# Attention on a ring of five PSUM banks, a 384-column first group, denominators inverted on ScalarE, and a new order of every engine

## The chip, the cores and the metric

The kernel runs on 8 cores of one Trainium2 chip. Each core takes one sequence of 512 rows by 128 columns; no core talks to another. The metric is device time in microseconds of the slowest core. Below, g is a group of query blocks, i a quad of four heads, t a tile of 128 rows, and k one of the three units of rows (tile 0; tile 1; tiles 2 and 3) in which the first part runs.

## The reference

All in fp32, x is 512 x 128 per core:

```
F(z)  = sqrt((z @ cos(theta+theta_noise))^2 + (z @ sin(phi+phi_noise))^2)
x1 = x + 0.5 * F(LN(x))
y  = LN(x1)
h  = y + attention(LN(y)*g1 + b1)       16 heads of 8, rotary q and k,
                                        keys j with i-128 <= j <= i
x2 = x1 + h + (silu(n2 @ w1) * (n2 @ w3)) @ w2,   n2 = LN(h)*g2 + b2
out = x2 + 0.5 * F(LN(x2))              hidden width 352
```

## The kernel before, in words

There is no planner: each engine (SyncE, GpSimd = POOL, ScalarE = ACT, VectorE = DVE, TensorE = PE) has its own instruction list, written out by hand at the end of its function, and semaphores join them. An engine runs its list in order, so a call that waits holds everything behind it. Nearly all ScalarE instructions are issued by one helper, so L335 is the line of all of them; they are told apart by their tiles.

**Head.** ScalarE loads a table set for the sines of the two angle matrices (`sines`, needs VectorE's `angle_weights`, which needs the DMA of `angles`), copies `xc` out of PSUM, loads the set with Ln and Exp (L487), then runs `square`, the square root as Ln and Exp, and the statistics' reciprocal roots in the same way, unit by unit. VectorE makes x1, its statistics and the normed rows; TensorE transposes and projects them; `rotate`, `rope_first`, `last_heads`, `split_heads` make rotated keys and block-diagonal queries.

**Attention.** 16 query blocks of 32 rows form five groups: four blocks in group 0, three in each other (L42). For a group and a quad one PSUM bank holds the scores. `mask(g, i)` writes the mask into it by a matmul (L954 for group 0, L956 else), `score(g)` adds q times k for all four quads (L977), `maximum(g, i)` takes the row maxima on VectorE (L703), `shift(g, i)` subtracts them by a matmul (L988), `exp(g, i)` or `exp_blocks(g, i)` writes `prob[:, i]` on ScalarE, and `turn(g, i)` transposes it in 32 x 32 blocks on VectorE (L713). Six (g, i) pairs, `OFFSET`, skip the shift: their maxima go in as the bias of three smaller activations. `weigh(t, i)` multiplies by the values with a ones column (L1010), so the denominator comes out with the sums; `normalise(t)` is a reciprocal (L718) and a multiplication (L721) on VectorE. Quad i always uses bank Si, so `mask(g, i)` waits for `exp(g-1, i)`. Group 0's blocks are each laid out 128 wide though block j has only 32(j+1) keys: 512 columns. `prob` has one slot for each quad, so `exp(g, i)` waits for `turn(g-1, i)`.

**After attention**, for each tile: `attn_T`, `project_out` (L1022), `residual` (L727), `h_stats_`, `norm2`, `normed2T`, `hidden` (L1031), `clamp_up` (L740), `hidden_gate` (L1044), `weight_up` (L745), the sigmoid on ScalarE in three activations (`sigmoid_exp`, `sigmoid_ln`, `sigmoid_out`), `gate`, `project_down` (L1050), `sum_x2` (L755), then the second F: `turned_x2`, `spectral_2` (L1060), `square_2`, `power_2`, `mag2_ln`, `mag2_exp`, `x3_` (L658) and the DMA of the tile. Tile 0's MLP lies between the work of groups 3 and 4; the rest follows attention.

`keep_warm(n, bank)` (L874) is n matmuls of 512 columns whose result nobody reads. There are 29: 12 up to `turned_x(2)`, 14 between there and `mask(4, 0)`, and 3 among the last calls.

Of the kernel before, what the change touches and what calls it, by code (L numbers as in the profile page):

```python
# [9 lines left out]
BF16 = mybir.dt.bfloat16  # L10
# [34 lines left out]

LAST_GROUP = tuple(max(g for g, blocks in enumerate(GROUPS) if blocks[0] < TJ * (t + 1)) for t in range(TILES))
# [5 lines left out]
NORM1_POOL = 2  # L52

# [13 lines left out]
def build(nc, x, angles, qkv, tables, late, out):  # L67
    ctx = ExitStack()
    with ctx:
# [11 lines left out]
        first_mask = sb("first_mask", [P, 4, P], BF16)  # L81
# [60 lines left out]
        SCORE_BANK = (S0, S1, S2, S3)  # L142
# [10 lines left out]
        CHAIN_BANK = (OUT_BANK, TURN_BANK, Y, S0)  # L153
        GATE_BANK = (X, X, S1, S3)
# [23 lines left out]
        def qk(name):  # L178
# [6 lines left out]
        scores, max_done, shifted, exp_done, turned, weighed, den_done, attn_done = (  # L185
            sem(n) for n in ("scores", "max_done", "shifted", "exp_done", "turned", "weighed", "den_done", "attn_done"))
# [23 lines left out]
        def layout(g):  # L210

            return GROUPS[g], (P if g == 0 else WIN)
# [24 lines left out]
        def _(pool):  # L237
# [17 lines left out]
            for j in range(3):  # L255
                g.memset(first_mask[:, j, 0:P - BQ * (j + 1)], NEG)
            g.tensor_copy(first_mask[:, :, P - BQ:P],
                          corner[:, 1:2, :].to_broadcast([P, 4, BQ])).then_inc(first_made, 1)
# [51 lines left out]
            ones_columns()  # L310
            power(1)
            power(2)
            norm1(2)
            rope_both()
            residual_input(0)
            rope_one(0)
            rope_one(1)
            residual_input(1)
            residual_input(2)
            residual_sum(0)  # L320
            norm2(0)
            residual_input(3)
            norm2(1)
            gate(0)
            gate(1)
            power_2(0)
            residual_sum(1)
            residual_sum(2)
            residual_sum(3)
# [3 lines left out]
        def _(act):  # L333
# [19 lines left out]

            def centred_x():
                act.wait_ge(xc_mm, 1)
                activation(xc[:], XC_BANK[:, 0:P], ACT.Copy).then_inc(xc_out, 1)
# [52 lines left out]
            def exp(g, i):  # L409
                act.wait_ge(shifted, handed_back(g, i))  # L410
                if g > 0:
                    act.wait_ge(turned, QUADS * (g - 1) + i + 1)
                blocks, cs = layout(g)
                n = len(blocks) * cs
                activation(prob[:, i, 0:n], SCORE_BANK[i][:, 0:n], ACT.Exp).then_inc(exp_done, 1)

            def exp_blocks(g, i):
                act.wait_ge(max_done, QUADS * g + i + 1)
                act.wait_ge(turned, QUADS * (g - 1) + i + 1)
                blocks, cs = layout(g)  # L420
                for m in range(len(blocks)):
                    part = slice(m * cs, (m + 1) * cs)
                    ins = activation(prob[:, i, part], SCORE_BANK[i][:, part], ACT.Exp, bias=nmax_offset[:, g, i, m:m + 1])
# [60 lines left out]
            turned_x(0)  # L484
            sines()
            centred_x()
            act.preload_act_table_set("natural_log_exp_and_others")  # L487
            act.wait_ge(consts_dve, 5)
            turned_x(1)
            square()  # L490
            x_ln(0)
            x_ln(1)
# [4 lines left out]
            turned_x(2)  # L497
            square(1)
            yn_ln(0)
            x_exp(1)  # L500
# [5 lines left out]
            y_ln(0)  # L506
            x_ln(2)
            mag_ln(2)
            yn_ln(1)
            y_exp(0)  # L510
# [3 lines left out]
            x_exp(2)  # L514
            split_heads(0, 1)
            split_heads(0, 2)
            normedT(1)
            y_ln(1)
            yn_ln(2)
            y_exp(1)  # L520
            yn_exp(2)
            y_ln(2)
# [4 lines left out]
            exp(0, 3)  # L527
# [3 lines left out]
            spread_values(0, 0)  # L531
            split_heads(1, 3)
            spread_values(0, 1)
            spread_values(0, 2)
            spread_values(0, 3)
            y_exp(2)
# [5 lines left out]
            exp(1, 2)  # L542
            exp(1, 3)
            split_heads(2, 3)
            spread_values(1, 0)
            attn_T(0)
# [3 lines left out]
            exp(2, 3)  # L550
            spread_values(1, 1)
            spread_values(1, 2)
            h_ln(0)
            h_exp(0)
            spread_values(1, 3)
            exp_blocks(3, 0)
            normed2T(0)
            attn_T(1)
            exp(3, 1)
            exp_blocks(3, 2)  # L560
            exp(3, 3)
            sigmoid_exp(0)
            sigmoid_ln(0)
            h_ln(1)
            h_exp(1)
            exp_blocks(4, 0)
            sigmoid_out(0)
            normed2T(1)
            attn_T(2)
            exp(4, 1)  # L570
            exp_blocks(4, 2)
            exp(4, 3)
            h_ln(2)
            h_exp(2)
            sigmoid_exp(1)
            sigmoid_ln(1)
            attn_T(3)
            normed2T(2)
            turned_x2(0)
            sigmoid_out(1)  # L580
            h_ln(3)
            h_exp(3)
            x2_ln(0)
            square_2(0)
            sigmoid_exp(2)
            normed2T(3)
            sigmoid_ln(2)
            sigmoid_out(2)
            mag2_ln(0)
            x2_exp(0)  # L590
            turned_x2(1)
            sigmoid_exp(3)
            sigmoid_ln(3)
            sigmoid_out(3)
            x2_ln(1)
            mag2_exp(0)
            x2_exp(1)
            square_2(1)
            turned_x2(2)
            x2_ln(2)  # L600
            mag2_ln(1)
            square_2(2)
# [634 lines left out]
```

## Time and profile before

| | us |
|---|---|
| median of 3 runs (66.03 to 66.22) | 66.20 |
| profiled execution, its own time | 66.22 |
| its span on the slowest core (core 5; others 63.8 to 64.3) | 64.4 |
| busy: PE / DVE / ACT / POOL | 53.3 / 48.8 / 47.4 / 17.6 |

The span runs from the first to the last instruction of a core; 1.8 us of the time lie around it. Start times below are us from the span's start. A row of the timeline gives the length of one instruction (or of a run of several), which overlaps the next one's start by its latency; what an instruction costs its engine is the distance from one start to the next.

### The profile page before, as it was taken

What the parts mean: (1) busy time and instruction counts of PE and PEld (TensorE: products, weight loads), DVE (VectorE), ACT (ScalarE), POOL (GpSimd) and SP (SyncE); (2) the same over time, 40 slices, a digit from 0 to 9 for tenths busy, and PEclk for the clock granted to TensorE, in tenths of its full rate; (3) what the DMA queues carried; (4) which work ended last, traced back from release to release, by engine and by line L of the source; (5) the groups of instructions that cost most, each with busy time, mean ns of one, the idle gap of its engine ahead of it and who ended that gap; (6) DMA issues with size and microseconds to landing.
All of it is one profiled execution on the core that took longest, in us unless ns stands there. A gap on an engine that the chain in (4) does not pass through costs nothing.

```text
span 64.4 us, 2463 instructions; the slowest of 8 cores (63.8 to 64.4 us)
## 1 busy us (share of the span) xinstructions
PE 53.3 (83%) x1023; PEld 37.5 (58%) x1023; DVE 48.8 (76%) x132; ACT 47.4 (74%) x141; POOL 17.6 (27%) x38
## 2 busy tenths in 40 slices
PE   0899948697999999999889898939999999799400
PEld 0335625273874865757357785839689799645100
DVE  1239029599899899995999999988997965985640
ACT  2513997989458999680998688683929889997940
POOL 5700162400368059300022600220600078002000
PEclk9999999999999999999999999999999999999998
DMA  0477597100000000000000000000000000000121
GB/s 0 141 192 147 116 313 313 64 0 0 15 5 0 0 0 10 0 10 0 0 0 0 10 0 0 10 0 10 0 10 0 0 10 0 0 0 0 44 76 44
DMA packets 1722, 2.48 MB, mean 39 GB/s; under 512 B 176, under 2 KB 1200, under 8 KB 1712
## 3 DMA queue, kind: packets, MB, share of 16 engines
q1 hardware_dynamic: 1568, 2.07, 11.5%
q10 hardware_dynamic: 144, 0.26, 1.1%
q8 instruction: 8, 0.13, 0.8%
q14 instruction: 2, 0.02, 0.1%
HBM read 2.07 MB, written 0.26 MB: 36 GB/s over the span
## 4 chain that ended last, share of the span: by engine, by line
PE 48%; DVE 19%; ACT 17%; issue 6%; DMA 5%; DVEq 0%
PE ps L1010 9%; PE ps L977 8%; DMA raw<-angles 5%; PE ps L988 5%; PE ps L1050 5%; PE ps L924 5%; DVE nmax L703 5%; ACT mag L335 4%; DVE nmax_offset L703 3%; PE ps L1031 3%; DVE prob_T L713 3%; PE ps L1044 2%; PE ps L937 2%; ACT sq L335 2%; PE ps L956 2%
## 5 line engine op out<-in xcount | busy, mean ns | idle before, releaser
L713 DVE STREAM_TRANSPOSE prob_T<-prob 128x480 f32<-128x480 f32 (+1 forms) x20 | 12.5, 659 | 0.1
L874 PE MATMUL ps<-ident_b 128*128 128x512 bf16 x29 | 10.7, 446 | 1.9 <-POOL ident_b L243 1.9
L335 ACT ACTIVATE prob<-ps 128x480 f32<-128x480 f32 (+1 forms) x14 | 8.1, 580 | 2.3 <-PE ps L988 2.1
L703 DVE TENSOR_REDUCE nmax<-ps 128x3 fp32r<-128x480 f32 (+1 forms) x14 | 8.8, 654 | 0.4 <-PE ps L977 0.3
L1010 PE MATMUL ps<-v_heads,prob_T 128*32 128x36 f32 x560 | 7.4, 202 | 1.0 <-issue 1.0
L1010 PEld LDWEIGHTS ps<-v_heads,prob_T 128*32 128x32 f32 x560 | 6.3, 110 | 3.0 <-issue 1.9
L988 PE MATMUL ps<-nmax,ident_r 128*128 128x480 f32 (+1 forms) x14 | 6.5, 464 | 0.7 <-DVE nmax L703 0.5
L335 ACT ACTIVATE prob<-ps,nmax_offset 128x160 f32<-128x160 f32 x18 | 5.8, 396 | 1.5 <-DVE nmax_offset L703 1.5
L335 ACT ACTIVATE ln_var<-mv,const_col 128x1 f32<-128x1 f32 (+1 forms) x17 | 4.7, 290 | 2.5 <-DVE mv L628 2.4
L977 PE MATMUL ps<-rope,q_heads 32*128 32x160 f32 (+4 forms) x128 | 5.6, 304 | 0.5 <-ACT q_heads L335 0.5
L874 PEld LDWEIGHTS ps<-ident_b 128*128 128x128 bf16 x29 | 3.1, 112 | 4.2 <-POOL ident_b L243 1.9
L977 PEld LDWEIGHTS ps<-rope,q_heads 32*128 32x128 f32 x128 | 4.4, 185 | 1.6 <-DVE rope L692 0.6
L924 PE MATMUL ps<-n1T,qkv_sb 128*128 128x128 f32 (+1 forms) x24 | 4.6, 324 | 0.3 <-ACT n1T L335 0.3
L703 DVE TENSOR_REDUCE nmax_offset<-ps 128x3 f32<-128x480 f32 x6 | 3.9, 644 | 0.7 <-PE ps L977 0.6
L335 ACT ACTIVATE q_heads<-rope,qkv_sb 128x128 f32<-128x128 f32 (+1 forms) x11 | 4.3, 444 | 0.0
L924 PEld LDWEIGHTS ps<-n1T,qkv_sb 128*128 128x128 f32 x24 | 3.5, 190 | 1.4 <-ACT n1T L335 1.0
L304 POOL TENSOR_TENSOR gated<-weighted,sig 128x384 f32<-128x384 f32 x2 | 2.0, 996 | 8.2 <-ACT sig L335 5.1
L988 PEld LDWEIGHTS ps<-nmax,ident_r 128*128 128x128 f32 x14 | 2.7, 193 | 2.2 <-DVE nmax L703 1.6
L1050 PE MATMUL ps<-late_sb,gated 128*128 128x128 f32 x24 | 3.6, 288 | 0.4 <-DVE gated L750 0.3
L1050 PEld LDWEIGHTS ps<-late_sb,gated 128*128 128x128 f32 x24 | 3.0, 193 | 1.1 <-DVE gated L750 1.0
L956 PE MATMUL ps<-corner,ident_b 128*128 128x192 bf16 x16 | 3.3, 251 | 0.4 <-ACT prob L335 0.2
L335 ACT ACTIVATE v_heads<-ps,qkv_sb 128x256 f32<-128x256 f32 x8 | 3.6, 501 | 0.0
(99 smaller groups left out, 112.9 us busy)
## 6 DMA issues: line engine op xcount, KB each, us to landing
late_sb<-late SPq DMA_DIRECT2D x1, 640.0 KB, 6.9
cos_sin<-tables SPq DMA_DIRECT2D x1, 512.0 KB, 5.7
qkv_sb<-qkv SPq DMA_DIRECT2D x1, 358.0 KB, 3.8
raw<-angles ACTq DMA_DIRECT2D x1, 256.0 KB, 3.5
out<-x SPq DMA_DIRECT2D x4, 64.0 KB, 1.6
xt<-x SPq DMA_DIRECT2D x2, 64.0 KB, 3.1
xt<-x SPq DMA_DIRECT2D x1, 128.0 KB, 3.7
```

The costliest lines, as they stand in the source:

```text
L304: g.tensor_tensor(gated[:, t], weighted[:, t], sig[:, t], ALU.mult).then_inc(gated_pool, 1)
L335: return nc.scalar.activation(*a, **k)
L703: v.tensor_reduce((nmax_offset if (g, i) in OFFSET else nmax)[:, g, i, 0:n], SCORE_BANK[i][:, 0:n * cs].rearrange("p (j c) -> p j c", c=cs ...
L713: v.transpose(dst, src).then_inc(turned, 1)
L874: mm(bank.rearrange("p (b n) -> p b n", b=4), ident_b[:, :], ident_b[:].unsqueeze(1).to_broadcast([P, 4, P]), start=True, stop=True)
L924: ins = mm(PROJ_BANK[k][i][:, at + m * n:at + (m + 1) * n], weights, n1T[:, cols(k)], start=True, stop=True)
L956: mm(corners(bank, n), ident_b[:, :], corner[:].unsqueeze(1).to_broadcast([P, n, 2, BQ]), start=True, stop=True, skip_group_check=True)
L977: ins = mm(SCORE_BANK[i][:, (m + 1) * cs - keys:(m + 1) * cs], q_heads[part, j].rearrange("p c n -> p (c n)"), rope[part, 1, low:low + key ...
L988: mm(SCORE_BANK[i][:, 0:n * cs].rearrange("p (j c) -> p j c", c=cs), ident_r[:, :], nmax[:, g, i, 0:n].unsqueeze(2).to_broadcast([P, n, cs ...
L1010: ins = mm(CHAIN_BANK[t][part, VC * i:VC * (i + 1)], prob_T[:, i, at:at + BQ], v_heads[:, key, i, :], start=(key == max(j - TJ, 0)), stop= ...
L1031: ins = mm(CHAIN_BANK[t][:, c * P:(c + 1) * P], w1[:, c * P:(c + 1) * P], n2T[:, tile_cols(t)], start=True, stop=True)
L1050: ins = mm(CHAIN_BANK[t][:, 0:P], gated[:, t, c * P:(c + 1) * P], w2[:, c * P:(c + 1) * P], start=(c == 0), stop=(c == CHUNKS - 1))
```

## The change

The scores go round five banks: the four of before and `OUT_BANK`, with (g, i) on bank (4g + i) mod 5, so a mask waits for the exponential that is five places earlier in the ring and not four. `CHAIN_BANK` and `GATE_BANK` move accordingly. Group 0 is laid out in 64 + 64 + 128 + 128 = 384 columns; its maxima and its shifts are two instructions each for a quad. For tiles 0 to 2 the reciprocal of the denominators is Ln and Exp on ScalarE. `xc` is copied out by VectorE instead of ScalarE. 16 of the 29 `keep_warm` matmuls go: the three behind `mask(0, 3)`, all others in the attention part but one, and the three at the end. All five lists are reordered (SyncE's is not). The core of the diff:

```diff
+FIRST_ENDS = (64, 128, 256, 384)
+ACT_SUMS = 3
-        SCORE_BANK = (S0, S1, S2, S3)
+        RING = (S0, S1, S2, S3, OUT_BANK)
+        def score_bank(g, i):
+            return RING[(QUADS * g + i) % len(RING)]
-        CHAIN_BANK = (OUT_BANK, TURN_BANK, Y, S0)
-        GATE_BANK = (X, X, S1, S3)
+        CHAIN_BANK = (X, TURN_BANK, Y, S1)
+        GATE_BANK = (S0, S0, S2, S3)
+        def even_parts(g):
+            if g == 0:
+                return (0, 2, FIRST_ENDS[0], 0), (2, 2, P, FIRST_ENDS[1])
+            return (0, len(GROUPS[g]), WIN, 0),
...
+            def den_ln(t):
+                act.wait_ge(weighed, QUADS * (t + 1))
+                oT = CHAIN_BANK[t][:, 0:HEADS * (HD + 1)].rearrange("p (h e) -> p h e", h=HEADS)
+                activation(rden[:, t], oT[:, :, HD], ACT.Ln).then_inc(den_lns, 1)
+            def den_exp(t):
+                act.wait_ge(den_lns, t + 1)
+                activation(rden[:, t], rden[:, t], ACT.Exp, scale=-1.0).then_inc(den_act, 1)
...
             def maximum(g, i):
+                for m, n, cs, at in even_parts(g):
+                    src = score_bank(g, i)[:, at:at + n * cs].rearrange("p (j c) -> p j c", c=cs)
+                    ins = v.tensor_reduce((nmax_offset if (g, i) in OFFSET else nmax)[:, g, i, m:m + n], src, AX, ALU.max, negate=True)
+                ins.then_inc(max_done, 1)
             def turn(g, i):
+                n = layout(g)[1][-1]
+                v.transpose(prob_T[:, i, at:at + n], prob[:, i, 0:n]).then_inc(turned, 1)
             def normalise(t):
-                v.reciprocal(rden[:, t], oT[:, :, HD]).then_inc(den_done, 1)
+                if t < ACT_SUMS:
+                    dve.wait_ge(den_act, t + 1)
+                else:
+                    v.reciprocal(rden[:, t], oT[:, :, HD]).then_inc(den_dve, 1)
...
             def mask(g, i):
-                if g > 0:
-                    pe.wait_ge(exp_done, QUADS * (g - 1) + i + 1)
+                user = QUADS * g + i - len(RING)
+                if user == -1:
+                    pe.wait_ge(rot_out[0], 1)
+                if user >= 0:
+                    pe.wait_ge(exp_done, user + 1)
```

The lists after the change, where the text below speaks of them (calls from left to right; ";" between places that matter, "..." where calls are left out):

```
ScalarE head   turned_x(0) turned_x(1) sines | table load | square x_ln(0) x_exp(0) mag_ln(0)
               centred_weights mag_exp(0) turned_x(2) x_ln(1) square(1) x_exp(1) yn_ln(0) ...
VectorE head   angle_weights centred_x x_stats(0) power x_stats(1) x1(0) ...
TensorE head   ... project(0,0) mask(0,0..1) project(0,1) mask(0,2..3) normedT(1) score(0)
               project(1,0) project(1,1) shift(0,0) mask(1,0) shift(0,1) shift(0,2) mask(1,1)
               normedT(2) shift(0,3) mask(1,2..3) project(2,0) score(1) mask(2,0) project(2,1) ...
ScalarE        ... exp(1,0..2) split_heads(2,3) spread_values(0,0..3) y_ln(2) exp(1,3) ...
VectorE        ... rotate(2,0) turn(0,3) maximum(1,0..2) rotate(2,1) maximum(1,3) turn(1,0..2)
   attention   maximum(2,0..3) turn(1,3) turn(2,0..1) normalise(0) turn(2,2) maximum(3,0..2)
               turn(2,3) maximum(3,3) turn(3,0..1) residual(0) normalise(1) h_stats(0)
               maximum(4,0) turn(3,2) maximum(4,1) turn(3,3) maximum(4,2) residual(1)
               maximum(4,3) h_stats(1) turn(4,0) normalise(2) turn(4,1..3) ; residual(2)
               clamp_up(0) h_stats(2) normalise(3) norm2(2) weight_up(0) clamp_up(1) ...
ScalarE tail   exp(4,3) attn_T(2) normed2T(1) ; sigmoid_exp(0) ... all four sigmoids, then
               square_2(0) x2_ln(0) ... with turned_x2(0) alone ahead of sigmoid_ln(3)
TensorE tail   hidden_gate(0) attn_T(2) weigh(3,0) ... hidden(1) ... project_out(3)
               hidden_gate(1) hidden(2) project_down(0) normed2T(3) hidden_gate(2) hidden(3)
               project_down(1) turned_x2(0) hidden_gate(3) spectral_2(0) project_down(2)
               turned_x2(1) project_down(3) turned_x2(2) spectral_2(1) turned_x2(3)
               spectral_2(2) spectral_2(3)
```

So `clamp_up(0)`, `weight_up(0)` and the three sigmoid activations of tile 0, which stood ahead of `turn(4, 3)` and of `exp(4, 1)` in their lists, now stand behind `turn(4, 3)` and `exp(4, 3)`; `normalise(0)`, which stood ahead of `maximum(2, 0)`, stands behind `turn(2, 1)`. GpSimd's list puts `residual_input(0)` ahead of `norm1(2)`, `ones_columns` behind the rotations, and both `norm2` ahead of `residual_sum(0)`.

## Rows read from the trace of the kernel before

**Rows 1.** The page: busy time by engine, the chain by engine.

```profile
PE 53.3 (83%) x1023; PEld 37.5 (58%) x1023; DVE 48.8 (76%) x132; ACT 47.4 (74%) x141; POOL 17.6 (27%) x38
...
PE 48%; DVE 19%; ACT 17%; issue 6%; DMA 5%; DVEq 0%
```

**Rows 2.** Four stretches, core 5: length, busy of each engine, granted clock, DMA.

```profile
16.80:26.28 9.48, 9.28 (x223) 6.76 (x221) 9.13 (x15) 8.17 (x23) 6.09 (x8) 1.00 0.02 5
26.28:32.37 6.09, 5.79 (x90) 3.45 (x83) 5.32 (x12) 3.76 (x11) 0.00 (x0) 1.00 0.01 3
32.37:47.79 15.42, 13.70 (x460) 10.86 (x464) 14.70 (x34) 11.66 (x35) 3.81 (x5) 1.00 0.01 3
47.79:64.40 16.61, 12.03 (x189) 9.38 (x188) 10.75 (x36) 12.38 (x40) 3.14 (x6) 0.99 0.06 18
```

**Rows 3.** Timeline, head: start, length, instruction, idle before.

```profile
5.33 0.42 DVE L642 SCALAR_TENSOR_TENSOR ang<-whole,turns 128x256 f32<-128x256 f32 x1
...
5.79 0.42 ACT L335 ACTIVATE spec_w<-ang 128x256 f32<-128x256 f32 x1 [1.04 <-DVE ang L642]
...
6.39 1.28 ACT L487 ACT_TABLE_LOAD   x1
...
7.69 0.28 ACT L335 ACTIVATE xT<-ps 128x128 f32<-128x128 f32 x1
...
7.86 0.38 ACT L335 ACTIVATE sq<-ps 128x256 f32<-128x256 f32 x1
```

**Rows 4.** Timeline of VectorE, attention.

```profile
16.80 1.89 DVE L703 TENSOR_REDUCE nmax<-ps 128x4 fp32r<-128x512 f32 x3 [0.28 <-PE ps L977]
...
30.02 0.66 DVE L703 TENSOR_REDUCE nmax_offset<-ps 128x3 f32<-128x480 f32 x1 [0.64 <-PE ps L977]
...
43.73 0.26 DVE L718 RECIPROCAL rden<-ps 128x16 f32<-128x16 f32 x1 [0.47 <-PE ps L1010]
44.02 0.29 DVE L721 TENSOR_TENSOR attn<-ps,rden 128x128 f32<-128x128 f32 x1
...
46.08 1.79 DVE L713 STREAM_TRANSPOSE prob_T<-prob 128x480 f32<-128x480 f32 x3
```

**Rows 5.** Groups by line and shape: count, busy us, mean ns.

```profile
L713 DVE STREAM_TRANSPOSE prob_T<-prob 128x480 f32<-128x480 f32 x16 | 9.9, 653 | 0.1
L713 DVE STREAM_TRANSPOSE prob_T<-prob 128x512 f32<-128x512 f32 x4 | 2.6, 686 | 0.0
L703 DVE TENSOR_REDUCE nmax<-ps 128x4 fp32r<-128x512 f32 x4 | 2.6, 683 | 0.3 <-PE ps L977 0.3
L740 DVE TENSOR_SCALAR up<-ps 128x384 f32<-128x384 f32 x4 | 2.2, 545 | 0.1
```

**Rows 6.** Timeline of TensorE, first groups.

```profile
15.64 1.17 PE L977 MATMUL ps<-rope,q_heads 32*128 32x32 f32 x32 [0.45 <-ACT q_heads L335]
...
20.86 1.13 PE L924 MATMUL ps<-n1T,qkv_sb 128*128 128x256 f32 x4
...
22.90 1.10 PE L977 MATMUL ps<-rope,q_heads 32*128 32x160 f32 x24
```

**Rows 7.** Timeline, second half: tile 0's sigmoid, and the end.

```profile
39.85 0.52 ACT L335 ACTIVATE sig<-up 128x384 f32<-128x384 f32 x1
40.40 0.62 ACT L335 ACTIVATE sig<-sig,const_col 128x384 f32<-128x384 f32 x1
...
56.40 0.52 ACT L335 ACTIVATE sig<-sig 128x384 f32<-128x384 f32 x1
...
61.61 0.31 ACT L335 ACTIVATE mag<-mag 128x128 f32<-128x128 f32 x1
...
62.02 0.35 DVE L658 SCALAR_TENSOR_TENSOR x<-mag,rstd,x 128x128 f32<-128x128 f32 x1 [0.37 <-ACT mag L335]
```

**Rows 8.** The filler matmuls: durations min/median/max; and core 0's last stretch.

```profile
L874 PE MATMUL ps<-ident_b x29: 379/379/634, 1.9 to 59.2; 128*128 128x512 bf16 x29
...
56.00:64.00 8.00, 3.95 (x21) 2.17 (x19) 4.10 (x14) 5.22 (x20) 0.45 (x1) 0.90 0.11 33
```

More of the change, by code:

```diff
@@ L419, in exp_blocks @@
                 act.wait_ge(turned, QUADS * (g - 1) + i + 1)
[L420 to L423, printed above, removed]
+                for m in range(len(GROUPS[g])):
+                    part = slice(m * WIN, (m + 1) * WIN)
+                    ins = activation(prob[:, i, part], score_bank(g, i)[:, part], ACT.Exp, bias=nmax_offset[:, g, i, m:m + 1])
                 ins.then_inc(exp_done, 1)
@@ L556, in _ @@
-            exp_blocks(3, 0)
+            attn_T(1)
+            exp(3, 3)
+            exp_blocks(4, 0)
             normed2T(0)
[L558 to L563, printed above, removed]
+            exp(4, 1)
+            exp_blocks(4, 2)
+            den_ln(2)
+            den_exp(2)
             h_ln(1)
             h_exp(1)
-            exp_blocks(4, 0)
-            sigmoid_out(0)
+            exp(4, 3)
@@ L568, in _ @@
+            attn_T(2)
             normed2T(1)
[L569 to L572, printed above, removed]
+            sigmoid_exp(0)
             h_ln(2)
             h_exp(2)
+            sigmoid_ln(0)
+            attn_T(3)
+            sigmoid_out(0)
+            normed2T(2)
             sigmoid_exp(1)
[L576 to L580, printed above, removed]
             h_ln(3)
             h_exp(3)
-            x2_ln(0)
@@ L779, in _ @@
             rope_first(0)
+            norm1(1)
             rotate(0, 1)
-            norm1(1)
+            last_heads(3)
             rope_first(1)
-            last_heads()
             x1_(2)
@@ L803, in _ @@
             turn(1, 2)
-            turn(1, 3)
-            normalise(0)
             maximum(2, 0)
@@ L1087, in _ @@
             project(1, 0)
+            project(1, 1)
+            shift(0, 0)
+            mask(1, 0)
+            shift(0, 1)
+            shift(0, 2)
+            mask(1, 1)
+            normedT(2)
+            shift(0, 3)
+            mask(1, 2)
+            mask(1, 3)
+            project(2, 0)
+            score(1)
+            mask(2, 0)
+            project(2, 1)
+            shift(1, 0)
+            shift(1, 1)
+            shift(1, 2)
             values(0)
-            shift(0, 0)
-            project(1, 1)
@@ L1091, in _ @@
-            shift(0, 1)
             values(1)
-            shift(0, 2)
-            normedT(2)
-            mask(1, 0)
-            shift(0, 3)
-            mask(1, 1)
-            mask(1, 2)
-            project(2, 0)
-            mask(1, 3)
-            project(2, 1)
-            score(1)
-            values(2)
-            shift(1, 0)
-            keep_warm(1, OUT_BANK)
-            shift(1, 1)
-            weigh(0, 0)
-            weigh(0, 1)
-            mask(2, 0)
-            shift(1, 2)
@@ L1111, in _ @@
-            weigh(0, 2)
-            shift(1, 3)
-            weigh(0, 3)
             mask(2, 1)
             mask(2, 2)
-            keep_warm(2, X)
             mask(2, 3)
-            keep_warm(1, X)
             score(2)
-            keep_warm(1, X)
+            keep_warm(1, TURN_BANK)
+            shift(1, 3)
+            weigh(0, 0)
+            mask(3, 0)
+            weigh(0, 1)
+            shift(2, 1)
+            weigh(0, 2)
+            values(2)
+            weigh(0, 3)
+            mask(3, 1)
```

326 lines of the change are left out of this document (157 added, 169 removed).

## The prediction

> **What bounds the kernel now.** I read the busy shares first, then the chain of waits, then the timelines. The shares name no single engine: TensorE 83%, VectorE 76%, ScalarE 74% of the span [rows 1]. The chain is 48% TensorE, but much of that is TensorE being last in a ring of handovers. Cut into stretches the picture is clearer [rows 2]. From the first score maximum (16.80) to the last `turn` (its run of three starts at 46.08 and lasts 1.79, minus the overlap of the latency: 47.79), VectorE is busy 9.13 + 5.32 + 14.70 = 29.15 of 30.99 us. It is the bound there, with 1.84 us idle, of which 0.64 before the maxima of group 2 and 0.47 before the third reciprocal [rows 4]. TensorE is busy 28.8 us in the same stretch, but 14 filler matmuls lie in or just ahead of it. After 47.79 nobody is full: ScalarE 12.38, TensorE 12.03, VectorE 10.75 of 16.61; that stretch is a chain of small dependent steps in which ScalarE comes nearest to a bound. The head up to 16.80 is a chain from the angles' DMA through ScalarE.
>
> **The head.** Before, ScalarE runs sines (5.79), `xc` (its start 6.12 is 0.33 later), table load (6.39, 1.28 long), `xT` of unit 1 (7.69, costs 0.17) and `square` at 7.86 [rows 3]. After, `xc` is VectorE's and `xT` of unit 1 goes into ScalarE's idle 1.04 us ahead of the sines, so the load can start at 6.12 and end at 7.40, and `square` starts at 7.42: 0.44 earlier. VectorE is free after 5.75 (it starts its last angle step at 5.33) and has no work due before `square`; the matmul on `xc` must end by 7.42 and would near 7.1, so the load hides it. From `square` on, Ln, Exp, statistics and transposes follow one another as before and keep the 0.44. Then `norm1(1)` and `last_heads` swap places, `x_exp(2)` no longer stands between the three `split_heads`, and three fillers and 2 x 0.1 us of mask columns go from TensorE ahead of `score(0)`: I take another 0.25. `score(0)` then starts near 14.95 in place of 15.64 [rows 6] and the first maximum near 16.1: **-0.7**. Bounds: 0.3 (only part of the 0.44 arrives) and 1.1.
>
> **The attention stretch.** VectorE's work, taken from its 29.15: four turns of 384 columns in place of 512. The 480 and 512 forms differ by 33 ns for 32 columns [rows 5], so 128 columns are worth 0.13 each, **-0.53**. Four maxima lose the same 128 columns (0.13 to 0.16 each) but are two instructions: by the 683 ns row, 512 columns at 1.04 ns are 0.53 and the rest, 0.15, is fixed, of which 0.10 shows from start to start. So -0.03 each, **-0.1**; bounds -0.5 (the second costs nothing) and +0.1. Three reciprocals, 43.73 to 44.02 start to start and 0.25 in the others: **-0.83**. Three pieces only move behind the last turn: `clamp_up(0)` and `weight_up(0)` at 0.47 each, `residual(2)` 0.2: **-1.13** here, back in the tail. Sum 29.15 - 2.59 = 26.55 busy.
>
> A rule speaks against the split maxima. The Trainium skill, "VectorE: DVE Perf Modes", section on the TRN2 errata, says that VectorE and ScalarE instructions with an SBUF source run slower than specified by a fixed cost per instruction. The maxima read PSUM; if the same held in full, the saving of columns would be eaten and the sum would be 0.1 us worse, inside the bounds above.
>
> What becomes of the 1.84 idle I worked out by walking the four lists in order with start-to-start costs (maximum 0.57, turn 0.59, exponential 0.46, in three blocks 0.87, `score` 1.05, `shift` 0.40, `weigh` 0.40 to 0.50). The walk in its fixed points: `score(0)` ends 16.1; `project(1, 0..1)` end 16.9; shifts of group 0 at 16.9, 17.35, 17.7; `normedT(2)` at 18.25 in place of 19.57, since nothing of `values` stands before it; `project(2, 0)` 19.2 in place of 20.86; `score(1)` no longer waits behind `project(2, 1)` and starts at 20.35 when the four `split_heads` are done, in place of 22.90 [rows 6]. VectorE: maxima of group 1 from 21.4 to 24.3, turns (1,0..2) to 26.1. Group 2's scores need `roped_pool` of the second key projection (`rotate(2, 1)` ends 23.7, GpSimd 0.75) and start 24.9, end 25.95: ready just as VectorE comes, and the 0.64 idle goes. Maxima of group 2 end at 28.35, `turn(1, 3)` at 28.9, `turn(2, 1)` 30.1. `score(3)` runs 30.0 to 31.1, VectorE asks for it at 31.0; `score(4)` 34.65 to 35.7, asked for at 35.9. The denominators' Ln and Exp cost ScalarE about 0.4 each time, the second of a pair starting behind the first's latency; they lie in its free time (it is busy 23.6 of 31.0 [rows 2]). They are due 29.9 against 30.4, 35.4 against 35.3 and 40.35 against 40.8, so one of three is late, by 0.1 to 0.2. So about 0.4 of idle is left. The stretch is then 26.55 + 0.4 = 26.95, from 16.1 to **43.05** in place of 47.79: -4.74, of which -1.13 is deferred work.
>
> The fifth bank is part of how the masks get ahead of the scores. It removes no work: it lets `mask(g, i)` run one exponential sooner. In my walk it matters for `mask(4, 3)`, which waits for `exp_blocks(3, 2)` (34.2) and not for `exp(3, 3)` (37.1, since `shift(3, 3)` is queued behind `score(4)`): with four banks this order would lock up, so the ring is what permits the order rather than a saving of its own. The single `prob` slot remains.
>
> **Fillers.** Of the 16, those in the attention stretch cost TensorE 0.22 each from start to start. Where TensorE waits behind VectorE they cost nothing; their removal is in the walk and is not added.
>
> **The tail.** Before, 47.79 to 64.40 is 16.6 us. After, it takes in tile 0's sigmoid (0.55 + 0.56 start to start [rows 7], and the last 0.45: 1.5), one n2T (0.36) and VectorE's 1.13. Walking it: `clamp_up(0)` ends 43.5 (in the fixed points of this part turn(4, 3) is at 42.8; the 0.25 is added at the end), sigmoid 0 runs 43.5 to 45.7 with statistics and `attn_T(3)` between its steps, sigmoid 1 46.1 to 47.9, n2T of tile 3 waits for TensorE until 48.25, sigmoid 2 48.6 to 50.15, sigmoid 3 50.35 to 52.15 (before: the last at 56.40 + 0.52 = 56.9). Then `gate(3)` 52.75, `project_down(3)` 53.1 to 54.0, `sum_x2(3)` 54.3, `turned_x2(3)` 54.9, `spectral_2(3)` 55.8; ScalarE has 5.2 us of squares, Ln and Exp still to do behind the last sigmoid, is held about 0.65 by TensorE, and ends its last Exp near 58.0 in place of 61.92. `x3_(3)` and the last DMA follow as before: 62.02 to 64.40 is 2.4. That is 60.4, plus the 0.25: **60.65**. The tail is 17.6 long in place of 16.6, 1.0 more for 1.9 us of added ScalarE work, since the rest of it fills idle time.
>
> **The sum.** 64.4 - 0.7 (head) - 4.04 (the rest of the 4.74) + 1.0 (tail) = 60.66. A walk at this grain drops waits of 0.02 to 0.1 at some thirty handovers that no longer have a queue in front of them; I add 0.3, giving a span of 61.0. With the 1.8 around the span, 62.8; the profiled time before is 66.22, the median 66.20, so no correction. **Forecast: 62.8 us**, own range 61.8 to 63.8.
>
> **Rivals.**
>
> *The lists don't mesh, and only removed work counts.* Then VectorE keeps its 1.84 idle, the head gives 0.7, VectorE's removed work 2.59, and the tail is ScalarE's and grows by the whole 1.5 + 0.36: 66.2 - 0.7 - 2.6 + 1.9 = 64.8, with a spread of 63.8 to 65.9. For it: three places where my walk has a score or a denominator due within 0.15 us of when VectorE wants it, and `exp(1, 3)` and `exp(2, 3)` stand behind four and three large copies. Against it: `score(1)` being 2.5 us earlier is large and simple.
>
> *TensorE's clock falls.* The slower side. The granted clock is 1.00 in all attention stretches [rows 2], 2.4 GHz; on core 0 it is 0.90 in the last 8 us, after TensorE had gone nearly idle [rows 8]. At the low level of 1.2 GHz a filler lasts 634 ns in place of 379 [rows 8], and spacing doubles. With the fillers gone, if the level is lost during the tail, its some 12 us of TensorE work double, about half of them on the chain: 62.8 + 6 = 69. It decides from 3.4 us of chain matmuls at the low level. Against: TensorE's real work is 53.3 - 16 x 0.22 = 49.8 us in a span of 61, still 82%; in my walk the longest pause of TensorE between `score(0)` and `spectral_2(3)` is about 0.5 us, and the tail is denser than before.
>
> The Trainium skill, "TensorE: Matmul & The Clock Gate", Part 1, says that the throttled state is the default and that activity releases it; that is why fewer fillers could cost, and the rows agree in that the level was lost only where the work ended.
>
> *No net change.* The mid-section gains about 2, and a mistake of order in the tail (four sigmoids ahead of every `square_2`) gives it back: within 0.3% (0.2 us, about what a measurement of this kernel can tell from no change).
>
> *More than forecast.* Idle in the tail shrinks too: 61 to 61.8.
>
> **How the numbers follow.** Forecast 0.62, no mesh 0.18, clock 0.08, no change 0.05, better 0.07. Faster 0.62 + 0.18 + 0.07 = 0.87, same 0.05, slower 0.08. The range 61.2 to 65.2 holds the forecast, most of the first rival and of the last.
>
> **What would show each step.** The second table load starts at 6.1 and `square` at 7.4; the first maximum at 16.1; `score(1)` at 20.4; VectorE at least 98% busy from the first maximum to the last turn, which ends near 43; one of three multiplications of `normalise` waits for ScalarE; the last sigmoid ends near 52.4 and the last Exp near 58.3; TensorE's clock at 1.00 until then. The prediction is wrong if the last turn ends after 45, or if the tail takes more than 19 us.

## The result, and the profile after

| | before | after |
|---|---|---|
| median, us | 66.15 (66.03 to 66.22, 4 runs) | 65.64 (64.85 to 66.81, 4 runs) |
| profiled execution, its own time | 66.22 | 65.76 |
| its span, slowest core | 64.4 | 63.9 |
| spans of the eight cores | 63.8 to 64.4 | 61.4 to 63.9 |

The ratio is 0.988, with a 95% interval of 0.984 to 0.991: 1.2% faster, 0.8 us by the ratio (0.6 to 1.0), 0.5 by the medians. The ratio leaves out the execution of 66.81 us, in which core 2 alone took 65.0 us at a mean granted clock of 0.959. Forecast were 62.8 us, 3.4 us faster, and the range of 61.2 to 65.2 does not reach 65.64. The sign was right and the size wrong.

The first thing to look at is the list of cores. Before, eight cores lay within 0.6 us; after, within 2.5, and the slowest alone sets the time.

```profile
core 0: 61.8 us, clock 0.988
core 1: 63.8 us, clock 1.000
...
core 5: 63.9 us, clock 1.000
core 6: 61.4 us, clock 0.986
```

The page of the profile of after, core 5 (busy us, share and count of instructions by engine; the instruction queue: packets, MB, share; then the chain by engine). Against [rows 1] "issue" rose from 6% to 9% of the chain. Keep the second line in mind: eight packets with 0.13 MB of instructions in them, 16 KB each; the page of before has the same eight.

```profile
PE 50.8 (80%) x1011; PEld 37.5 (59%) x1011; DVE 47.2 (74%) x134; ACT 47.1 (74%) x146; POOL 17.5 (27%) x38
...
q8 instruction: 8, 0.13, 1.0%
...
PE 41%; ACT 32%; issue 9%; DVE 8%; POOL 5%; ACTq 0%; POOLq 0%; DVEq 0%
```

The timeline of core 5 after, ScalarE and VectorE (start, length, instruction, idle before it and what ended it):

```profile
6.14 1.28 ACT L510 ACT_TABLE_LOAD   x1
...
7.51 0.38 ACT L355 ACTIVATE sq<-ps 128x256 f32<-128x256 f32 x1
...
16.20 1.68 DVE L735 TENSOR_REDUCE nmax<-ps 128x2 fp32r<-128x128 f32 x6
...
20.86 0.69 DVE L713 TENSOR_TENSOR rot<-ps,cos_sin 128x512 f32<-128x512 f32 x1 [0.45 <-PE ps L957]
...
32.01 0.29 DVE L753 TENSOR_TENSOR attn<-ps,rden 128x128 f32<-128x128 f32 x1 [1.27 <-ACT rden L355]
...
37.87 0.29 DVE L753 TENSOR_TENSOR attn<-ps,rden 128x128 f32<-128x128 f32 x1 [0.56 <-ACT rden L355]
...
43.79 0.29 DVE L753 TENSOR_TENSOR attn<-ps,rden 128x128 f32<-128x128 f32 x1 [0.68 <-ACT rden L355]
43.99 1.79 DVE L742 STREAM_TRANSPOSE prob_T<-prob 128x480 f32<-128x480 f32 x3
...
55.35 0.52 ACT L355 ACTIVATE sig<-sig 128x384 f32<-128x384 f32 x1
...
61.03 0.31 ACT L355 ACTIVATE mag<-mag 128x128 f32<-128x128 f32 x1
```

And its two stretches, to be held against [rows 2] (length, busy of PE, PEld, DVE, ACT, POOL, granted clock, DMA):

```profile
16.20:45.73 29.53, 25.73 (x741) 19.35 (x739) 26.24 (x56) 22.30 (x68) 8.35 (x13) 1.00 0.02 4
45.73:63.90 18.17, 13.33 (x200) 10.95 (x199) 11.77 (x39) 13.57 (x44) 4.79 (x8) 1.00 0.06 16
```

The head on this core came as forecast. In the attention stretch VectorE's work shrank to 26.24 us (26.55 was forecast), yet it is idle for 3.3 us of 29.53, not 0.4: 2.5 us of it ahead of the three multiplications of `normalise`, 0.45 ahead of `rotate(2, 0)`. All three multiplications name ScalarE's `rden` as what they waited for. One line further back stands TensorE, and there is the reading that decides this case. TensorE of core 5, in order: the first two of after, the row below of before.

```profile
30.86 0.28 PE L970 MATMUL ps<-qkv_sb,n1T 128*32 128x32 f32 x10 [1.10 <-issue]
...
42.70 0.51 PE L1043 MATMUL ps<-v_heads,prob_T 128*32 128x36 f32 x34 [1.16 <-issue]
```

```profile
43.03 0.67 PE L1010 MATMUL ps<-v_heads,prob_T 128*32 128x36 f32 x49 [0.97 <-issue]
```

"<-issue" says that nothing which the profile shows was waited for. Both pauses of after lie inside one call, among small matmuls that need nothing new. Core 6, with a span of 61.4 us, ran the same call of `values(2)` with no gap and paused 0.36 us at the second place; its last `turn` ended at 43.4, where 43.05 was forecast, with VectorE idle for 1.29 us before that and not for 3.29. TensorE's rows of core 6, and its attention stretch in the columns of above:

```profile
28.87 0.76 PE L970 MATMUL ps<-qkv_sb,n1T 128*32 128x32 f32 x58
...
40.36 0.51 PE L1043 MATMUL ps<-v_heads,prob_T 128*32 128x36 f32 x34 [0.36 <-issue]
...
15.97:43.40 27.43, 25.26 (x741) 19.12 (x739) 26.14 (x56) 22.22 (x68) 8.38 (x13) 1.00 0.02 4
```

### The profile page after: what moved, and what is told of

Read it like the earlier page. It is cut to its first block, busy times and chain, and to the rows that moved or that the text cites. A ratio compares the mean times of both kernels' runs of the same rounds, so it can differ in the third digit from the quotient of the medians.

```text
span 63.9 us, 2449 instructions; the slowest of 8 cores (61.4 to 63.9 us)
## 1 busy us (share of the span) xinstructions
PE 50.8 (80%) x1011; PEld 37.5 (59%) x1011; DVE 47.2 (74%) x134; ACT 47.1 (74%) x146; POOL 17.5 (27%) x38
## 2 busy tenths in 40 slices
DMA packets 1722, 2.48 MB, mean 39 GB/s; under 512 B 176, under 2 KB 1200, under 8 KB 1712
## 4 chain that ended last, share of the span: by engine, by line
PE 41%; ACT 32%; issue 9%; DVE 8%; POOL 5%; ACTq 0%; POOLq 0%; DVEq 0%
PE ps L1043 9%; ACT sig L355 7%; PE ps L907 5%; PE ps L1022 5%; PE ps L1011 5%; ACT mag L355 5%; PE ps L957 3%; ACT sq L355 3%; ACT ln_var L355 3%; ACT rstd L355 3%; ACT q_heads L355 3%; ACT prob L355 3%; PE ps L1064 3%; PE ps L912 3%; PE ps L991 2%
## 5 line engine op out<-in xcount | busy, mean ns | idle before, releaser
L742 DVE STREAM_TRANSPOSE prob_T<-prob 128x480 f32<-128x480 f32 (+1 forms) x20 | 11.9, 629 | 0.0
L1043 PE MATMUL ps<-v_heads,prob_T 128*32 128x36 f32 x560 | 8.5, 202 | 1.2 <-issue 1.2
L735 DVE TENSOR_REDUCE nmax<-ps 128x3 fp32r<-128x480 f32 (+2 forms) x18 | 8.5, 510 | 0.1
L355 ACT ACTIVATE prob<-ps 128x480 f32<-128x480 f32 (+1 forms) x14 | 7.4, 546 | 1.5 <-PE ps L1022 1.3
L907 PE MATMUL ps<-ident_b 128*128 128x512 bf16 x13 | 5.8, 535 | 1.9 <-POOL ident_b L259 1.9
L1022 PE MATMUL ps<-nmax,ident_r 128*128 128x480 f32 (+2 forms) x18 | 6.6, 407 | 0.4
L309 POOL TENSOR_SCALAR y<-x,mv,rstd 128x128 f32<-128x128 f32 x4 | 3.2, 795 | 11.7 <-ACT rstd L355 11.7
L355 ACT ACTIVATE xT<-ps 128x128 f32<-128x128 f32 (+1 forms) x7 | 2.0, 282 | 2.8 <-PE ps L912 2.8
L314 POOL TENSOR_SCALAR n<-h,mv,rstd 128x128 f32<-128x128 f32 x2 | 1.6, 794 | 7.7 <-ACT rstd L355 7.7
L1064 PE MATMUL ps<-n2T,late_sb 128*128 128x128 f32 x24 | 3.6, 288 | 0.0
```

The lines of the kernel that those rows point to most:

```text
L309: g.tensor_scalar(y[:, t], x1[:, t], mv[:, 1, t, 0:1], rstd[:, 1, t:t + 1], ALU.subtract, ALU.mult).then_inc(y_ready, 1)
L355: return nc.scalar.activation(*a, **k)
L735: ins = v.tensor_reduce((nmax_offset if (g, i) in OFFSET else nmax)[:, g, i, m:m + n], src, AX, ALU.max, negate=True)
L742: v.transpose(prob_T[:, i, at:at + n], prob[:, i, 0:n]).then_inc(turned, 1)
L907: mm(bank.rearrange("p (b n) -> p b n", b=4), ident_b[:, :], ident_b[:].unsqueeze(1).to_broadcast([P, 4, P]), start=True, stop=True)
L1022: ins = mm(dst, ident_r[:, :], nmax[:, g, i, m:m + n].unsqueeze(2).to_broadcast([P, n, cs]), start=False, stop=True, skip_group_check=True)
```

## The experiments

**Where the pauses lie.** I counted the instructions in TensorE's list (matmuls, weight loads, semaphore instructions) up to each pause on every core. Every pause comes right behind instruction 698 + 256k. Before: only 1466, on all eight cores, 0.70 to 1.07 us. After: 698 on cores 1, 3 and 5 (0.88, 0.89 and 1.10), 1466 on all eight (0.36 to 1.43), 1722 on core 4 (0.24). The DMA records of the instruction queue show when a new piece comes: on core 5 after, pieces start at 28.00 and 40.04 and take 1.33 and 1.31 us; TensorE goes on at 30.86 and 42.70, 1.53 and 1.35 us after they landed. Core 6: 38.07 + 0.92, on again at 40.36. The same holds for all fourteen traces of this case, eight cores each: of 112 pauses over 0.2 us that name "issue", every one lies at such a border and ends 1.25 to 1.60 us after the piece for that border landed (the first piece goes with 442, and each further one with the next border). At the 600 borders without such a pause TensorE never goes on sooner than 1.22 us after the landing.

Theory A follows: instructions come to TensorE in pieces of 256; where small matmuls use up what is left of a piece faster than the next is brought, TensorE stands still. A matmul with its load is two instructions, and `weigh` runs 40 matmuls and 40 loads in 0.50 us, so 256 of them in 1.6 us. The Trainium skill, "Runtime: NRT & Kernel Launch", section on instruction fetch mechanics, says that an engine's instructions are refilled in blocks of 16 KiB, 256 instructions, the next fetched while the current one runs, and that crossing a border is mostly hidden. The packets and the spacing of the pauses agree with the size; the 0.36 to 1.43 us do not agree with "mostly hidden" for a stretch of small matmuls. The rivals: the pause belongs to the instruction at which it stands, the gain is lost to TensorE's amount of work (C), or to the denominators on ScalarE (D).

**Shift the count by 98.** The seven wide fillers in the head between `turned_x(0)` and `spectral(1)` as 56 small ones:

```diff
-            keep_warm(2, S3)        # and 1, 1, 2, 1 further down
+            tick(2, S3)             # the same
+            def tick(n, bank):
+                for _ in range(8 * n):
+                    mm(bank[0:BQ, 0:BQ], ident_b[:, 0:BQ], ident_b[:, 0:BQ], start=True, stop=True)
```

> The changed kernel with the seven 512-column fillers between turned_x(0) and spectral(1) each replaced by eight 32-column ones: 49 more matmuls, so 98 more TensorE instructions (matmul and weight load), in about the same 1.5 us. Theory A (the issue pauses lie at block borders of TensorE's instruction stream, 256 apart): they stay at instruction 698 + 256 k counted from the start, so they move 98 instructions back in the program. The long pause leaves the middle of weigh(2, 2) and comes about where TensorE waits for normed2T(0) anyway, the one in values(2) moves into weigh(0, 1) or vanishes; span of the slowest core 62.0 to 63.5. Theory B (something at that place in the program: a bank, an operand, a semaphore): the pauses stay inside weigh(2, 2) and values(2), now at instructions 796 and 1564, with the span as in the changed kernel, 63.2 to 63.9.

69.19 us against 66.36 of before, ratio 1.043 (1.035 to 1.050). The pauses left their old places on all cores and stand at 1210 and 1978, on all eight cores, in other calls of `weigh`. 1210 is 698 + 512 of the new count: in after's own count those calls are 98 earlier. On core 0:

```profile
39.55 0.39 PE L1047 MATMUL ps<-v_heads,prob_T 128*32 128x36 f32 x20 [1.31 <-issue]
```

So the border is counted, not tied to an instruction. But A's hope that the shift would bring a faster kernel fell too: the new borders lie where matmuls are denser, and the pauses are 0.78 to 1.87 us each. Spans are 64.1 to 67.0, and not for the pauses alone, since the edit also took the wide fillers out of the head. On cores 0, 2 and 6 TensorE's record of the full clock begins only at 13.4 to 14.6, against 4.8 to 6.3 on the others, and their first maximum starts at 18.9 to 19.1 against 16.2 to 16.6, some 2.6 us later. The same six matmuls of the head on core 0 and on core 7:

```profile
10.95 2.74 PE L942 MATMUL ps<-spec_c,xT 128*128 128x256 f32 x6
...
9.04 1.56 PE L942 MATMUL ps<-spec_c,xT 128*128 128x256 f32 x6
```

Cores 1 and 4 fell to clock 0.50 for a while behind the second border. The three cores that kept their clock, 3, 5 and 7, took 64.1 to 64.8 us.

**`values(2)` earlier**, so that the first border falls elsewhere:

```diff
             values(1)
+            values(2)
             mask(2, 1)
...
             weigh(0, 2)
-            values(2)
```

> The changed kernel with values(2) moved from behind weigh(0, 2) to behind values(1): the same instructions, but the 248 small ones of weigh(0, 1..3) and values(2) no longer stand in one run. Theory A (a block of 256 small instructions is used up faster than the next one comes): the pause near 30 us goes on all cores, the one near 42 stays; score(2) starts up to 0.4 later, and the slowest core gains 0.5 to 1.2 against the changed kernel. Theory C (the forecast was missed by the handovers of the order, not by pauses): score(2) being 0.4 later costs 0.3 to 0.5 and nothing comes back.

65.31 us, ratio 0.983 (0.976 to 0.990). No core pauses at 698 any more; at 1466 they pause for 0.33 to 1.43 as before, and the spans are 62.1 to 63.6. A pause can be placed, one at a time. The time itself doesn't show the 0.5 to 1.2 us that A gave: the interval holds the changed kernel's ratio of 0.988 too.

**Half the instructions of `weigh`.** A float32 matmul is two instructions, in bfloat16 it is one (`weigh` has 560 matmuls in the trace of after and 280 in this kernel's):

```diff
-        prob = sb("prob", [P, QUADS, 4 * P])     # and prob_T, v_heads
+        prob = sb("prob", [P, QUADS, 4 * P], BF16)
```

> The changed kernel with probabilities, their transpose and the values in bf16: the 280 matmuls of weigh are one pass each in place of two, so 560 fewer of some 2,040 TensorE instructions; the precision of that product is changed. Theory A: both pauses are gone on all eight cores, all cores agree within 0.5 us, and the span is at most 61.0, less by what shorter weigh and turn bring (up to 2 us more). Theory C: the cores lose no pauses but the denominators are still waited for, and the span stays above 62.5.

62.45 us, ratio 0.944 (0.939 to 0.948), with less precision in the probabilities and values. The group of `weigh` on core 2, to be read against the one of after with 560 matmuls, 8.5 us and 1.2 of idle "<-issue":

```profile
L1043 PE MATMUL ps<-v_heads,prob_T 128*32 128x36 bf16 x280 | 4.3, 181 | 0.1
```

The longest pause of any core is 0.46 us and the spans are 59.8 to 60.9: closer together, if not within the 0.5 us that A gave. Its time is near the one forecast for the change, but the edit also takes 4 us of TensorE's work away, so alone it does not part A from C. The same edit in the kernel **before** does:

> The kernel before with probabilities, their transpose and the values in bf16, as in e1_bf16 (560 fewer TensorE instructions; the precision of that product is changed). Theory A: the change is worth some 3.4 us where nobody pauses for instructions, so this kernel is 3 to 4 us above e1_bf16 (65.5 to 66.4) and its pause near 42 us, 0.7 to 1.1 on every core, is gone. Theory C (the new lists mesh badly and the change is worth 1 us whatever TensorE's instructions do): 63.0 to 64.0.

64.77 us, ratio 0.979 (0.975 to 0.983), no pauses, spans 62.3 to 62.9. It lies between A's and C's bounds, so neither came out as it was put. By the ratios before gains 1.4 us from this edit and after 2.9. The 1.5 between them is about what the slowest core of after had paused longer than that of before: 2.26 against 0.97 us. With hardly a pause left in either kernel, the change is worth 64.77 - 62.45 = 2.3 us, the same by the ratios, and not the 0.8 of the float32 pair. What shorter products of `weigh` give each kernel by themselves is in these numbers and wasn't parted from the pauses.

**The denominators back on VectorE.**

```diff
-ACT_SUMS = 3
+ACT_SUMS = 0
-            den_ln(0)               # and den_exp, for tiles 0 to 2
```

> The changed kernel with all four reciprocals on VectorE (no Ln and Exp of the sums on ScalarE). The prediction's step (each reciprocal moved saves VectorE 0.25 to 0.29 in a stretch where it is the bound): 0.6 to 0.9 us slower than the changed kernel. Rival D (VectorE waits for ScalarE's denominators 0.56 to 1.27 us three times on core 5, so the path TensorE to Ln to Exp to VectorE is longer than the reciprocal in place): within 0.3 us of the changed kernel, or faster, and the three waits before the multiplications are gone or shorter by 0.3.

65.14 us, ratio 0.984 (0.978 to 0.989): not slower than after. On core 5 nothing waits at `normalise(0)` now, and the last `turn` ends near 44.6:

```profile
30.83 0.26 DVE L744 RECIPROCAL rden<-ps 128x16 f32<-128x16 f32 x1
31.13 0.29 DVE L747 TENSOR_TENSOR attn<-ps,rden 128x128 f32<-128x128 f32 x1
...
32.44 0.66 DVE L729 TENSOR_REDUCE nmax_offset<-ps 128x3 f32<-128x480 f32 x1 [0.44 <-PE ps L1005]
```

In after the 0.83 us taken off VectorE are thus paid back by waits. I read it so, though no run parts it further: the sums come from TensorE, and whatever is late there goes through two ScalarE latencies before VectorE can go on. Whether ScalarE's form is worth something when nobody pauses is asked of the bfloat16 kernels, below.

**The fillers of before.** The 17 fillers behind `mask(0, 3)` taken out of before's list, nothing else:

```diff
-            keep_warm(3, TURN_BANK)
             normedT(1)
...
-            keep_warm(1, OUT_BANK)     # and all further ones
```

> The kernel before with its fillers behind mask(0, 3) taken out (17 matmuls of 512 columns, 34 of its 2,068 TensorE instructions), nothing else. The prediction's step (fillers cost nothing where TensorE waits for VectorE): -0.3 to 0. Rival E (TensorE's list is the path there, a filler costs its 0.22): 0.5 to 1.5 us faster than before. The prediction's clock rival: slower, with a granted clock under 0.95 ahead of the last 5 us.

67.73 us; runs scatter from 65.67 to 68.34 and give no ratio. In the profile five cores keep their clock and take 63.4 to 63.9, about 0.5 less than in before (over all four executions, cores at full clock: 63.5 against 63.9). Three do not. Core 2, 66.2 us (columns as in the stretches above, the last but two is the granted clock):

```profile
10.00:17.00 7.00, 5.08 (x54) 3.34 (x52) 5.69 (x23) 6.24 (x25) 1.29 (x3) 1.00 0.07 27
17.20:20.40 3.20, 3.20 (x71) 2.55 (x71) 2.23 (x4) 1.19 (x2) 1.55 (x3) 0.50 0.01 3
...
27.00:34.00 7.00, 5.23 (x117) 3.40 (x108) 6.42 (x14) 4.90 (x13) 0.83 (x2) 1.00 0.00 0
34.20:37.40 3.20, 3.20 (x78) 2.49 (x82) 2.00 (x6) 1.93 (x6) 1.53 (x2) 0.50 0.02 5
```

The level falls to 1.2 GHz behind stretches in which TensorE was busy 5.08 and 5.23 of 7.00 us; on core 2 of before the same two windows hold 5.69 and 6.58, and the clock stays. But cores 1, 3, 5 and 6 of this kernel were busy 5.09 to 5.11 in both and kept their level, so what decides between the cores is open. The Trainium skill, "TensorE: Matmul & The Clock Gate", Part 1, says that the throttled state is the default and activity releases it; the trace agrees in that the level held in before, where these windows were fuller. So the fillers cost about 0.5 us and bought the clock, in this order of work: three of its four executions had cores that lost it, and none of the 22 executions of before whose cores are on record did.

**The changed functions with before's lists** (ring, 384 columns, `xc` on VectorE; reciprocals on VectorE; no fillers behind `normedT(1)`):

```diff
-ACT_SUMS = 3
+ACT_SUMS = 0
-            (the changed lists of all engines)
+            (the lists of before)
```

> The changed kernel's functions (five banks, 384 columns, xc copied by VectorE, reciprocals all on VectorE) run by the lists of before, without the fillers behind mask(0, 3). By the prediction most of the gain is idle time that the new lists remove: this kernel keeps group 0's 0.6 us and loses the rest, 0.5 to 1.0 below e2_before_nofill. Rival: the banks bring their own gain, the masks no longer waiting for the exponential four places back, 1.5 or more below e2_before_nofill.

67.74 us, ratio 1.020 (1.012 to 1.029). The clock fell on five cores, at 16.5 to 24 or 32.6 to 36. The untouched cores 1, 2 and 3 have spans of 63.5, 63.1 and 62.9, against 63.4 to 63.9 of the kernel just above; over all executions the cores at full clock take 63.1 against 63.5. So the functions alone give some 0.4 us, where 0.5 to 1.0 was expected, and part of it is a shorter pause at 1466 (0.61 and 0.63 us on cores 2 and 3, against some 0.82 there). The rest of the change's gain is, by this difference, in the new order. That order also mostly holds the clock without the 16 fillers, though not always: in one of the first four executions of the changed kernel a core was at 0.959, and in one of four each with `values(2)` early and with 512 columns (below) a core was at 0.96.

**384 columns or 512 in group 0**, beside the changed kernel once more:

```diff
-FIRST_ENDS = (64, 128, 256, 384)
+FIRST_ENDS = (128, 256, 384, 512)
-                return (0, 2, FIRST_ENDS[0], 0), (2, 2, P, FIRST_ENDS[1])
+                return (0, 4, P, 0),
```

> The changed kernel with the first group laid out in 512 columns again, one maximum and one shift for a quad (8 fewer VectorE and TensorE instructions in all). The prediction's step: 0.53 for the turns and 0.1 for the maxima, so 0.6 us slower than e3_after_again, with the last turn 0.6 later. Rival: group 0 is not VectorE-bound, since VectorE waits for project(2, 0) there (0.45 us idle in the changed kernel), and only 0.1 to 0.3 is lost.

> The changed kernel, unaltered, once more beside the others. In its first profile the span of a core was 61.0 plus 1.26 times the sum of TensorE's issue pauses in it (0.36 to 2.31 us). Theory A: the same line within 0.3 us on all eight cores, with pauses again only behind instruction 698 and 1466 (+256 k), though on other cores than before. If the spread of the cores has another cause (die, DMA, clock), the sums don't order the spans.

65.11 us, ratio 0.984 (0.981 to 0.987), and 65.12 us, ratio 0.985 (0.982 to 0.988): no difference, less even than the 0.1 to 0.3 of the rival. The narrower layout saves VectorE the work that was forecast and more (a `turn` of 384 columns takes 550 ns, of 512 took 686 [rows 5]; the split maxima start every 0.53 us for a quad, the whole ones every 0.60), but most of the saving ends in the 0.45 us that VectorE waits for `project(2, 0)` ahead of `rotate(2, 0)`, and with 512 columns that wait is gone. In the second run of the changed kernel the pauses stand at the same two borders again, but the first now on cores 0, 1, 2 and 7: the place is fixed by the program, the core is not.

**Both repairs in float32**: `values(2)` early and reciprocals on VectorE.

> e1_values and e1_dve_recip together: values(2) behind values(1) and all reciprocals on VectorE, in fp32 like the kernel before. Theory A: no pause at 698, the one at 1466 stays (0.3 to 1.4), spans 61.8 to 63.3, and 0.3 to 1.0 us faster than e3_after_again. If the two edits only gained by chance alignments, it is the same as e3_after_again.

64.73 us, ratio 0.979 (0.976 to 0.982), spans 61.8 to 63.0. It has the lowest median of the float32 kernels, 1.3 us under before. Its interval overlaps those of the two kernels whose edits it joins, so it isn't shown that it beats both.

**The fastest that I could think of**: bfloat16, reciprocals on VectorE, and `rope` and `q_heads` in FP32R, which takes instructions from `score` as well.

> e1_bf16 with the four reciprocals on VectorE, and rotated keys and queries in float32r, so that each score matmul is one pass in place of two (64 fewer matmuls and 64 fewer weight loads). Theory A: few pauses are left to win, each score stretch is up to 0.5 us shorter and VectorE waits less for group 3: 0.5 to 1.5 below e1_bf16's 62.45, no pauses over 0.3. If VectorE is the bound throughout: within 0.3 of e1_bf16.

63.68 us, ratio 0.962 (0.957 to 0.966): 1.2 us slower than the plain bfloat16 kernel. The stretches of core 0 tell why; first this kernel, then the plain one:

```profile
15.00:34.50 19.50, 16.37 (x352) 10.87 (x352) 18.94 (x45) 16.64 (x50) 7.01 (x9) 1.00 0.01 3
35.00:41.50 6.50, 5.67 (x106) 4.45 (x106) 6.24 (x17) 4.58 (x15) 0.79 (x1) 0.50 0.01 3
```

```profile
15.00:34.50 19.50, 17.67 (x404) 12.59 (x404) 18.81 (x43) 16.69 (x51) 7.02 (x9) 1.00 0.01 3
35.00:41.50 6.50, 5.91 (x125) 4.53 (x124) 6.38 (x18) 4.94 (x19) 0.81 (x2) 1.00 0.01 3
```

With 1.3 us less work on TensorE ahead of it, the clock was at 0.50 from 34.8 to 41.6 on core 0, and in some stretch between 32.3 and 44.6 on each of the others. Theory G: work taken from an engine that wasn't the bound cost it its clock. To part the clock from the reciprocals I ran bfloat16 with reciprocals on VectorE alone:

> e1_bf16 with the four reciprocals on VectorE, without e2_bf16_best's float32r scores. Theory G (e2_bf16_best lost by TensorE's clock, which fell to 1.2 GHz in the middle on all cores): the clock holds, and it is within 0.3 us of e1_bf16 or up to 0.5 better, 62.0 to 62.6. If the reciprocals were what cost e2_bf16_best its 1.2 us, it comes out near 63.7.

62.99 us, ratio 0.954 (0.952 to 0.955), spans 60.3 to 61.2, the clock holds on all cores of all four executions; that is above the 62.0 to 62.6 of theory G and under its rival's 63.7. So the FP32R edit alone loses the clock; that it does so by its smaller work is argued. By the ratios this edit, with its shorter scores and the fall of the clock together, cost 0.5 of the 1.2 us, and the reciprocals 0.6 (0.2 to 1.0 by the intervals' ends): where nobody pauses and VectorE is the bound, taking three of them off it is worth most of the 0.83 that I had counted.

**What a pause costs.** Over the eight cores of the changed kernel I set each core's span against the sum of its pauses (0.36 to 2.31 us): span = 61.0 + 1.26 x pauses, correlation 0.99. In the second run of it: 61.7 + 0.96 x pauses (0.86), where the first line was to hold within 0.3 us and its cores lie up to 0.75 above it; before: 63.0 + 1.19 x pauses (0.77). Eight cores that run one program differ mostly by what they paused. In the kernel with small fillers the three cores that kept their clock lie on the first line too (2.96, 3.15 and 2.65 us of pauses, 64.8, 64.8 and 64.1), and the five that lost it lie 1.4 to 2.8 us above. By these lines the two kernels without pauses would stand at about 63.0 and 61.0 to 61.7, an estimate of 1.3 to 2.0 us for the change, somewhat under the 2.3 of the bfloat16 pair. It is a fit over cores, not a run without pauses.

## Why the prediction was wrong

*The head* was right in its times on core 5: table load at 6.14 (6.1), `square` at 7.51 (7.4), the first maximum at 16.20 (16.1). The gain of 0.7 was counted from core 5 of before, whose first maximum was the latest of the eight; over all cores it moved from 16.56 to 16.17 in the mean, 0.4 us, near the lower bound of 0.3.

*VectorE's work* was right in sum, 26.24 us against 26.55, and wrong in worth. The 384 columns, **-0.53** and **-0.1**, gave nothing in time, since VectorE then waits for `project(2, 0)`: the walk started it at 19.2, it started at 19.69, and the walk had no wait for it. The split maxima were worth -0.27 (0.53 against 0.60 us a quad), so the second instruction didn't eat the saving. The reciprocals, **-0.83**, gave nothing in float32 and about 0.6 in bfloat16: the denominators were to be late once by 0.1 to 0.2, and were late on core 5 by 1.27, 0.56 and 0.68. The 0.56 stands on all eight cores, and on core 6 it is the only one of the three, so it is the true size of the misfit of ScalarE's Ln and Exp; the rest are pauses of TensorE. The walk had the right one of the three late, and too little.

*The idle that is left*, **0.4**, is the step that failed. It was 3.3 us on core 5, where TensorE paused 2.26 us, and 1.3 on core 6, where it paused 0.36. The walk gave `weigh` 0.40 to 0.50 us for every call, the cost of one without a pause, although before has one with 0.97 us of "<-issue" in the middle of `weigh(2, 2)`. The prediction says nothing of that gap, and so left out a term that the change could not remove: a border every 256 instructions, wherever it falls. This counts twice: the forecast took away a pause that stayed at 1466, about 0.9 us, and it knew nothing of the one that came at 698. The last `turn` ended at 45.73 in place of 43.05, and the text named 45 as its own bound for being wrong. The span of core 6, 61.4 us, is within 0.4 of the 61.0 that was forecast for all.

*One time for eight cores.* Before paused on all cores by about the same, so its slowest core was like the others. After pauses on some cores at 698, and the metric takes the worst of eight. The rival "the lists don't mesh" gave 64.8, the nearest in time, with a spread of 63.8 to 65.9 that holds the result, but by luck, for its mechanism is another; on core 6 the lists did mesh, within 0.4 us of the walk, and `score(1)` began at 20.85 on core 5 against 20.35.

*The tail*, 17.6, was 18.17 on core 5: x3 at 61.45, the last sigmoid 3.5 us later than forecast, of which 2.7 came from the attention stretch. The DMAs did as before.

*The clock*, 8% for a fall, held in both profiled executions of the changed kernel; in one of its eight executions one core was at 0.959. The step "fillers cost nothing where TensorE waits" was half wrong: on the cores at full clock the kernel before lost 0.5 us to them. But the rival was nearer than it looked: the same cut in before's order, small fillers in place of wide ones in the head, and 1.3 us less work in the bfloat16 kernel all lost the clock.

*Still open:* why the first border costs three or four cores a pause and the others none. On cores 1, 3 and 5 the new piece started at 28.0, after TensorE had waited for `exp(1, 3)`; on the others at 26.2 to 26.7, when fewer instructions had been used. What starts the fetch was not tested, nor what decides on which cores the clock falls.

## What to carry to other kernels

Look at "<-issue" gaps inside runs of small matmuls and count TensorE's instructions up to them: if the distances are multiples of 256, the gap belongs to the count, stays when the work around it shrinks, and costs about its own length (0.96 to 1.26 times it by the fits). One instruction in place of two for each matmul, with the shorter work that came with it, helped more here than any reordering; moving a call away from the border removed one pause. And before taking work or fillers from an engine that is not the bound, see how busy it stays: its clock is part of what it was doing.

## What the hardware showed that I had not expected

- At a pause TensorE goes on 1.25 to 1.6 us after its piece of instructions has landed, and the fetch itself takes 0.9 to 1.5 us: 2.2 to 2.9 us from a fetch's start. In after 95 to 189 instructions were left when a fetch that led to a pause started; used up sooner than that, they leave TensorE standing, for 0.2 to 1.87 us in these traces, always at a multiple of 256 from each other.
- The same program pauses at the first border on cores 1, 3 and 5 in one execution and on 0, 1, 2 and 7 in another, with spans from 61.4 to 63.9 us.
- In the stretch 17.20 to 20.40 with the granted clock at 0.50 TensorE was busy for 3.20 of 3.20 us, so a low clock can show as a full engine and not as an idle one.
